# Final layer norms of the first eight batches at every second slot, with five result tiles and the last bias behind the splits

**Profile.** The page is one execution under the profiler, slowest core; times in us unless marked ns, Lnnn a source line. Parts: engine busy times, 40 slices in busy tenths (PEclk is TensorE's granted clock), DMA queues, the critical chain, the costliest instruction groups (busy, mean ns, idle before and its releaser), DMA issues.

```text
span 1016.8 us, 26341 instructions
## 1 busy us (share of the span) xinstructions
PE 968.5 (95%) x9513; PEld 684.0 (67%) x9513; DVE 840.6 (83%) x1879; ACT 691.8 (68%) x1520; POOL 452.2 (44%) x883
## 2 busy tenths in 40 slices
PE   7989999998799999999999999999999999999995
PEld 4765655555577777777777777677777777777763
DVE  5465777765689989988989899989898988998996
ACT  3345666665377777776776777777777677777775
POOL 4522222224334444444444358863443435534455
PEclk9889999999899999999999999999999999999998
DMA  9100000001344344344343444444434434344321
GB/s 233 41 1 0 2 0 0 0 1 44 123 137 160 127 153 144 128 160 137 129 166 131 141 156 143 143 138 140 158 127 152 146 131 166 128 147 150 128 97 33
DMA packets 109527, 112.86 MB, mean 111 GB/s; under 512 B 23355, under 2 KB 83519, under 8 KB 109407
## 3 DMA queue, kind: packets, MB, share of 16 engines
q1 hardware_dynamic: 108478, 111.09, 32.6%
q0 software_dynamic: 128, 0.14, 0.1%
q10 hardware_dynamic: 800, 0.05, 0.1%
HBM read 6.90 MB, written 2.10 MB: 9 GB/s over the span
## 4 chain that ended last, share of the span: by engine, by line
PE 74%; DVE 12%; POOL 5%; issue 4%; ACT 4%; DMA 0%; DVEq 0%; SPq 0%; POOLq 0%; ACTq 0%
PE bank L1317 73%; DVE region L1176 3%; DVE region L1108 1%; POOL hl L602 1%; POOL hl L599 1%; DVE region L998 1%; ACT region L845 1%; DVE region L1103 1%; ACT region L821 1%; POOL region L672 1%; DVE region L1096 1%; DVE region L963 1%; ACT region L715 1%; ACT L821 0%; DVE region L1089 0%
## 5 line engine op out<-in xcount | busy, mean ns | idle before, releaser
L1176 DVE TENSOR_REDUCE region<-bank 128x2 f32<-128x512 f32 x768 | 493.1, 675 | 64.9 <-PE bank L1317 54.3
L845 ACT ACTIVATE region<-bank 128x512 f32<-128x512 f32 x768 | 406.2, 599 | 177.3 <-PE bank L1317 166.5
L1317 PE MATMUL bank<-st 64*128 64x256 f32 x3072 | 311.4, 326 | 9.3 <-DVE region L1176 8.3
L1317 PEld LDWEIGHTS bank<-st 64*128 64x128 f32 x3072 | 245.5, 192 | 24.6 <-DVE region L1176 10.2
L1317 PE MATMUL bank<-region 128*32 128x256 f32 (+3 forms) x3554 | 250.0, 377 | 1.7 <-ACT region L845 0.7
L1317 PEld LDWEIGHTS bank<-region 128*32 128x32 f32 (+2 forms) x3554 | 130.6, 117 | 84.5 <-issue 15.8
L621 POOL TENSOR_TENSOR mxp<-region,one_col 128x16 bf16<-128x16 f32 x96 | 20.8, 217 | 344.8 <-DVE region L1176 344.8
L1317 PE MATMUL bank<-mst,ones 64*128 64x512 bf16 x768 | 152.5, 387 | 0.5 <-ACT region L845 0.2
L602 POOL TENSOR_TENSOR hl<-qk,hl 128x512 fp32r<-128x512 f32 x96 | 122.5, 1276 | 7.5
L599 POOL TENSOR_TENSOR hl<-qk,one_col 128x512 fp32r<-128x512 f32 x96 | 99.9, 1040 | 10.1 <-ACT qk L810 9.9
L1317 PEld LDWEIGHTS bank<-mst,ones 64*128 64x128 bf16 x768 | 37.9, 93 | 85.9 <-issue 38.6
(11 more groups left out here) (194 smaller groups left out, 1222.5 us busy)
## 6 DMA issues: line engine op xcount, KB each, us to landing
st<-hl SPq DMA_DIRECT2D x384, 256.0 KB, 2.6
mst<-mrows SPq DMA_DIRECT2D x384, 4.0 KB
out<-xall SPq DMA_DIRECT2D x14, 128.0 KB, 1.8
xall<-in_L_attn_hidden_states SPq DMA_DIRECT2D x1, 768.0 KB, 7.6
cst<-in_constants SPq DMA_DIRECT2D x1, 514.5 KB, 3.9
xT<-in_L_ffn_Wq SPq DMA_DIRECT2D x1, 384.0 KB
xT<-in_L_ffn_Wk SPq DMA_DIRECT2D x1, 384.0 KB
xT<-in_L_ffn_Wv SPq DMA_DIRECT2D x1, 384.0 KB
```

The costliest lines, as they stand in the source:

```text
L845: act.activation(to, x_bank(x, k, e)[:, :].rearrange("p (j q) -> p j q", j=2), ACT.Exp).then_inc(B["exp_ok"], 1)
L1176: dve.tensor_reduce(mx[s.n % 2][:, to:to + 2], s_bank(s, k, e)[:, :].rearrange("p (j k) -> p j k", j=2), AX_X, ALU.max, negate=True).then_ ...
L1317: return pe.matmul(o, w, x, start=start, stop=stop, skip_group_check=skip)
```

**Old kernel.**

- median of 3 runs: 1020.2 us (1018.4 to 1020.35)
- profiled execution, its own time: 1018.69 us
- its span: 1016.8 us
- busy: PE, DVE, ACT, POOL: 95%, 83%, 68%, 44%
- chain that ended last: PE 74%, DVE 12%, POOL 5%
- POOL busy from 570 to 580 us, and from 620 to 630 us: 5.04 us, 8.37 us of 10
- DVE busy in the same two stretches: 8.61 us, 9.22 us
- PE clock granted in both: 1.00
- start of DVE's L1192 (once per slot) in two ordinary slots: 580.76 us, 588.29 us
- DVE's L1196 in these two slots: 0.42 us each

**Reference program.**

```python
nodes = {-1: inputs}
for c in range(6):
    nsrc = min(c + 1, 5)
    ...
    q = ew[c, 0] * (nodes[in_q] @ We[eq] + be[eq])
    k = ew[c, 1] * (nodes[in_k] @ We[ek] + be[ek])
    v = ew[c, 2] * (nodes[in_v] @ We[ev] + be[ev])
    o = _mha(q, k, v, Wq[c], Wk[c], Wv[c], Wo[c])      # 8 heads of 16
    nodes[c] = act_w[c] * o + q
out = nodes[5]
return (out - mean(out)) * rsqrt(var(out) + 1e-6) * ln_g + ln_b
...
x = x + ffn(layernorm(x))
```

**Patch.** The final norms of batches 0 to 7 are taken up at every second slot: batch f's statistics, root with rows, and scaling with store come f slots later than before, in slots 47 + 2f, 48 + 2f and 49 + 2f. Batches 8 to 13 stay at one per slot. The new function `final_at(t, behind)` tells for each slot which batch is due. Instead of three result tiles there are five, so that the results wait in them. On GpSimd the addition of the last node's bias stands behind the split of queries and keys and no longer ahead of it.

```diff
-FYS = 3
+FYS = 5
...
-        UW = 20128
+        UW = 20640
...
+        def final_at(t, behind):
+
+            for f in range(LATE):
+                lb, pace = f % LIVE, 2 if f < LIVE else 1
+                n = (f // LIVE * NODES + NODES - 1) * LIVE + lb
+                if t == n + (pace - 1) * lb + behind:
+                    return Step(n)
+            return None
...
# SyncE
-                if v is not None and v.last and v.f < LATE:
+                v = final_at(t, V_AT)
+                if v is not None:
                     sp.wait_ge(B["out_ok"], v.f + 1)
...
# GpSimd
                 if m is not None:
                     split_maxima(m)
-                if z is not None and z.last and z.f < LATE:
-                    bias_last(z)
                 if at_slot(t, 1) is not None:
                     split(at_slot(t, 1))
+                last = final_at(t, Z_AT)
+                if last is not None:
+                    bias_last(last)
...
-                if w is not None and w.last and w.f < LATE:
+                w, v = final_at(t, W_AT), final_at(t, V_AT)
+                if w is not None:
                     final_root(pool, w)
-                if v is not None and v.last and v.f < LATE:
+                if v is not None:
                     pool.wait_ge(B["off_ok"], v.f + 1)
                     final_scale(pool, v)
...
# ScalarE
-                if w is not None and w.last and w.f < LATE:
+                w = final_at(t, W_AT)
+                if w is not None:
                     if w.f > 0:
...
-                if w is not None and w.last and w.f < LATE:
+                if w is not None:
                     final_rows(w)
...
# VectorE
-                if z is not None and z.last and z.f < LATE:
-                    final_stats(z)
+                last = final_at(t, Z_AT)
+                if last is not None:
+                    final_stats(last)
```

**Forecast.** VectorE was taken to set the long second-stage slots. Of 6.8 us lost about 1 us stays, a gain of 5.8 us, plus 0.2 us in the last six batches: 1020.2 - 6.0 = 1014.2 us, range 1012.6 to 1017.4 us.

**Effect.** The kernel needs nearly the same time, 0.49% less.

| | before | changed |
|---|---|---|
| median of 6 runs | 1018.97 us (1015.16 to 1020.35) | 1012.99 us (1009.57 to 1014.99) |
| ratio | | 0.9951, 95% interval 0.993 to 0.9972 |
| profiled execution, its own time | 1018.69 us | 1014.45 us |
| its span | 1016.8 us | 1012.6 us |
| first transposition of the second stage | 286.32 us | 286.75 us |

The kernel became faster by 0.49%, with an interval of 0.28% to 0.70%. The second stage alone is 4.47 us shorter in the trace, and that is the change's own part: the first stage, which it doesn't touch, is 0.43 us longer in the trace of the changed kernel. By these two traces the other 1.5 us of the 5.98 us between the medians don't come from the stage that was changed.

What follows compares the result with a forecast made beforehand.

Steps and rivals of the forecast that it cites:

- The wait: Second stage, seven slots of 8.45 us: VectorE's aggregation waits 0.54 us for GpSimd's root of the batch before; the change removes it.
- The held product: Same slots: VectorE's normalisation product takes 0.93 instead of 0.42 us while overlapping GpSimd's subtraction of the split; the change removes this.
- The earlier split: GpSimd, second stage: with the addition no longer in front, the split starts 0.73 us earlier and the product is no longer held.
- the last six batches: Final norms still at every slot: they keep the aggregation's wait and gain perhaps 0.2 us from the split starting earlier.
- statistics at 0.02 us: Cost that stays in second-stage slots: eight slots of statistics lose about 0.02 us each.
- the slots of root and rows at 0.1 us: Cost that stays in the second stage: eight slots of root and rows lose 0.1 us each.
- The 0.36 us: Loss of the slot with root and rows but no statistics before the change: 7.89 us against 7.53 us.
- 6.8 us lost before: Second stage before the change: nine intervals lose 6.8 us in all against ordinary slots of 7.53 us.
- The other side: Second stage: addition and scaling hold VectorE's product 0.5 us in every second slot, root and rows cost 0.36 us in others: 1020.6 us.

**Why the prediction was right, and which of its terms were off.**

**The main cause.** A slot is one step of the pipeline, 7.52 us where nothing disturbs it; with one final norm after another seven slots took 8.45 us. The main cause was one wait: mean and variance of a batch lay in a single tile, and VectorE's aggregation of the next batch stood 0.54 to 0.58 us in every slot until GpSimd had finished the root from it. With a second such tile and nothing else changed, the kernel at its old pace took 0.9945 of the time before (0.9924 to 0.9966), and its second stage 714.93 us against 719.01 us before and 714.54 us with the whole change. The change takes this wait away by another way: with every second slot the root of a batch is done a slot before the next statistics.

**What bounds the slots.** The prediction said that VectorE made seven slots 8.45 us long, by this wait and by a product that was held 0.51 us, and it counted both as lost. The wait was read rightly, the rest only by half. The chain of work that ended last shows a loop over two engines: GpSimd began when VectorE's last maxima were through, worked 6.2 us up to the end of the root (609.29 to 615.48 us), and VectorE's aggregation and remaining maxima filled the 2.3 us until GpSimd could begin again, 8.46 us in all. The held product lies beside this loop. It stretched the root's first operation from 0.19 to 0.37 us, but the 0.51 us that VectorE lost by it lie, by the trace, ahead of a wait that would otherwise have been longer. No run freed the product and left the wait. GpSimd's work thus did set the slots, but only through the wait: with two tiles for mean and variance the seven took 7.93 us each although GpSimd had the same work and was 84% busy, and TensorE took over most of the chain (82% from 611 to 655 us).

**The held product.** The prediction said that VectorE's product took 0.93 instead of 0.42 us because GpSimd's subtraction ran beside it. The mechanism held: in the kernel before the subtraction ran from 612.16 to 613.44 us and the product from 612.79 to 613.72 us; where the addition stood there instead, from 609.19 to 609.91 us, the product ran from 609.27 to 610.20 us; and with neither of the two beside it, the product took 0.43 us at the old pace too. Both inputs of the product lie in SBUF, the on-chip memory that these engines share. The Trainium skill, SBUF — State Buffer, section "Who interferes with whom", says that a VectorE instruction with two SBUF inputs and a GpSimd instruction that reads SBUF exclude each other and that the later one waits until the first is through. The trace agrees but for the first 0.14 us: the held product ended 0.28 us after GpSimd's operation, not 0.42 us, and an operation that ended 0.14 us after the product's start cost it no more than 0.01 us. Where the product came first, GpSimd was held: the first operation of the scaling took 0.91 instead of 0.73 us, and a small operation of the root 0.36 instead of 0.22 us. VectorE's maxima, which have one input from PSUM, kept their 675 ns in both kernels. Once the wait was gone, taking the hold away by an addition at the end of GpSimd's slot gave another 1.7 us over the seven slots, after 3.6 us for the wait.

**The earlier split.** The step that failed: the prediction said that the split, 0.73 us earlier by the new order, would free the product, and it gave the last six batches 0.2 us for it. The operation that had been moved away came to stand beside the product itself. With the new order alone the kernel before kept intervals of 8.38 to 8.46 us, a product of 0.93 us, and a second stage of 718.97 us; the last six batches gained nothing (8.36 us after 8.35 us). And with the old order at the new pace the stage took 714.62 us against 714.54 us. What the traces show of why the product is free in the changed kernel is its place in time: GpSimd starts its slot when VectorE's last maxima are through. Where VectorE then also waits for TensorE, as in slot 49 of the changed kernel, its transposition comes 2.98 us after GpSimd's first operation, and the product 4.00 us after it, when GpSimd's addition has 0.14 us to go; in slot 50 of the kernel before, without that wait, the transposition came after 2.47 us and the product after 3.49 us, 0.65 us before the end of the split.

**What was left.** The prediction had statistics at 0.02 us and the slots of root and rows at 0.1 us, 1 us over sixteen slots. Measured are 2.4 us, 0.30 us for each pair of slots. This is the mis-sized term, and it is the statistics: with the changed kernel's statistics of these eight batches left out the intervals were 7.51 to 7.55 us, root and rows included, and the stage 2.16 us shorter. The 0.02 us came from the spacing of VectorE's transpositions in slots 47 and 48. TensorE's own records in the kernel before show what that spacing hid: the scores at the turn from slot 46 to 47, and at the turn from 47 to 48, when VectorE comes later by the statistics,

```profile
592.44 1.06 PE L1317 MATMUL bank<-st 64*128 64x256 f32 x12
...
595.29 0.39 PE L1317 MATMUL bank<-mst,ones 64*128 64x512 bf16 x2
...
599.99 1.32 PE L1317 MATMUL bank<-st 64*128 64x256 f32 x12
...
603.10 0.39 PE L1317 MATMUL bank<-mst,ones 64*128 64x512 bf16 x2
```

took 1.06 and 1.32 us: 0.26 us lost on the engine that is always busy. TensorE's next matmuls with `mst` started 7.81 us apart (595.29 and 603.10 us), while VectorE's transpositions were only 7.55 us apart: they came 0.54 us behind these matmuls in slot 47 and 0.28 us in slot 48. VectorE had slack and seemed to have lost nothing; the debt appears in the interval behind. The 0.36 us that the prediction read off the slot with root and rows alone stand behind a slot with statistics too, and are by this reading such a debt at least in the main, since without statistics the slots with root and rows took 7.51 to 7.55 us.

**The sum.** 6.8 us lost before was right (127.16 us for 16 intervals of 7.52 us). 6.0 us of gain were forecast, and the trace of the second stage has 4.5 us. The measured time of 1012.99 us is inside the range of 1012.6 to 1017.4 us, 1.2 us below the forecast of 1014.2 us. The two medians lie 5.98 us apart, which looks like the forecast gain to the last digit; that is luck, for 1.5 us of it aren't in the stage that was changed. The median before also came out at 1018.97 us over six runs, 1.2 us below the 1020.2 us that the prediction started from.

**The other side.** The forecast's strongest way to no gain was that addition and scaling hold the product in every second slot. In the changed kernel the product took 0.42 to 0.47 us in all of them: the addition was nearly through when it began, and of the scaling and the product it was the scaling that was held. At one batch per slot the addition did hold the product.

**What to carry to other kernels.**

When several engines pass small results along in a pipeline, look at the buffer of a few bytes before moving work: a second tile for mean and variance removed almost the same 4 us as a new schedule with five result tiles. When an operation is moved out of the way of another engine, look up what then runs in its place, for here its own 0.73 us did the same harm. When a wait closes a loop between two engines, follow the chain all the way round: a delay on one engine that the wait swallows costs nothing until the wait is gone. And read the price of added work on the engine that is always busy, over two slots or more: distances on an engine with slack show it one interval late.

**What the runs showed of the hardware.**

The traces differ most in the first stage, which the change doesn't touch. The first transposition of the second stage came between 281.94 and 286.82 us in seven profiled executions of seven kernels whose first stages are alike. The granted TensorE clock of the first 100 us was 0.93 in the earliest, 0.88 in the two latest and 0.90 or 0.91 in the others. Each kernel was profiled in one execution, so that the same holds between executions of one kernel is likely but not shown. The row of each, from the view by windows: stretch, its length, PE, PEld, DVE, ACT and POOL busy, granted clock, DMA share, GB/s.

```profile
0.00:100.00 100.00, 85.45 (x520) 57.44 (x521) 59.54 (x187) 44.06 (x94) 38.08 (x70) 0.93 0.28 70
```

```profile
0.00:100.00 100.00, 86.15 (x461) 57.13 (x462) 54.38 (x175) 43.00 (x93) 35.01 (x64) 0.88 0.28 70
```

The first is the kernel with two tiles for mean and variance, the second the one that also has the addition last. From 35 to 40 us the first was granted 1.00, the higher of the clock's two levels (2.4 GHz), and the second 0.50, the lower (1.2 GHz), although TensorE had been busy 2.7 us of the 5 us before in both; why it differs from run to run stays open. A difference of 0.4% such as this change's is read with more certainty from the span of the stage that it touches than from single times.

I had not expected that statistics in every slot (intervals of 7.80 and 7.56 us in turn, with no wait and a free product) cost no more per two slots than statistics in every second slot (7.80 and 7.55 us). Why a second one in the pair is free isn't settled by these runs.
